# Row numbers of list copies loaded by rounds and ahead, empty tiles written later, seven whole slots in front

## The chip, the core and the metric

The kernel runs on one core of a Trainium2 chip. The core has five engines that run their own instruction streams and wait for each other through semaphores: TensorE (PE, matmuls, and its weight loads PEld), VectorE (DVE), ScalarE (ACT), GpSimd (POOL) and SyncE (SP, which here issues DMAs and loads registers). Sixteen DMA engines move data. The metric is the device time of one execution in microseconds (us), the median of several.

## The reference

The input is 8192 tokens of width 128 (128 sequences of 64). Each token goes through a causal cross attention and then a mixture of eight experts with two chosen, beside one shared expert:

```python
x = x + xattn(layernorm(x), ctx_1024, ctx_1024)      # causal softmax attention, one head
xt = layernorm(x).reshape(-1, 128)
logits = xt @ gate_w.T
_, idx = top_k(logits + beta, 2)                     # two of eight experts
probs = sigmoid(take_along_axis(logits, idx))
c = zeros(B, 8).at[arange(B)[:, None], idx].add(probs)
h = silu(einsum('bh,ehm->bem', xt, gate_proj_w)) * einsum('bh,ehm->bem', xt, up_proj_w)
combined = einsum('beh,be->bh', einsum('bem,emh->beh', h, down_proj_w), c)
x = x + combined + shared_expert(xt)                 # the same form, one expert, M = 256
```

## The kernel before, in words

**First part, to about 176 us.** Sixteen groups of 512 tokens go through attention, the router and the shared expert. Each token is given a slot by its pair of experts (28 pairs) and its row (128 values, its number, two weights) is scattered to DRAM (`sorted_rows`). The sum so far goes to `out`.

**Second part: the chosen experts.** The sorted rows are cut in tiles of 128 rows. A *whole* tile holds tokens of one pair of experts only: one slot runs both experts on it. What is left over of each pair, less than a tile, is put together by lists: the left-overs that share their lower expert make the *lower* lists, and the same rows, ordered anew, make lists by their higher expert. So a left-over row is worked on twice: in a lower tile with the lower expert, which makes a *partial* result, and later in a higher (upper) tile with the higher expert, whose result is added to the partial one. There are 33 tiles of each kind (`ENTRIES`), worked on two at a time in 17 dual slots (`DUALS`), and 37 whole tiles (`FULL`). The order of the slots is a list (line 73): `HEAD` whole ones, the 17 lower duals, `MID` whole ones, the 17 higher duals, the rest of the whole ones.

**What each engine does in the second part.**
- PE, per slot i: gate and up matmuls of slot i (L1795), the transpose of slot i + 2 (L1771), the down matmuls of slot i - 1 (L1814). Whatever its transposes wait for stops it as a whole.
- DVE: the product t_hid (L1372), the copy of the transposed tile (L1363), the weighted output (t_out, L1399; partial results L1388; higher tiles L1391). Ahead of the slots it makes the tables: which rows the lower tiles gather (`gather_rows`), the tables of entries (`entry_tables`), the rows that the lists' parts come from (`source_rows`).
- POOL: a gather for every lower tile (L610) and an indirect DMA that adds every finished tile of 128 rows to `out` (L626). In its program the first `HEAD` adds stand between the gathers 9 and following.
- SP: everything else that moves. It loads the tiles (`load_tile`; 20 buffers, `NR`), and stores each partial tile to `listed_rows` (`store_part`, L399), loading further tiles between. When all are stored, it puts the higher lists together by 28 copies within DRAM (`copy_part`, L427): list l has l + 1 parts, and part r + 1 may only be copied when part r has landed, since a copy moves a whole tile's rows and its tail is overwritten by the next. The order `parts` takes four lists at a time. Behind these stand 7 padding tiles at the lists' ends (`pad_list`, L434), 6 empty tiles (L502), and then the loads of the higher tiles (L390).

The addresses of these DMAs are known only on the chip. SP reads them from tables in SBUF into registers (`row_numbers`, L416, shown as TENSOR_LOAD), up to four values at a time, and reckons with them (the ISA and MOVE rows of L427). In `copy_part` the values still missing are loaded right before the copy. Since the lists of a round come in falling order, each copy finds its own missing, and there is a pair of loads ahead of every copy.

Of the kernel before, what the change touches and what calls it, by code (L numbers as in the profile page):

```python
# [13 lines left out]
P = 128  # L14
# [9 lines left out]
def build(nc, x, ctx_in, ctx_cols, gate_w, beta, gate_proj, up_proj, down_proj, shared_gate, shared_up,  # L24
# [9 lines left out]
    G = N // GN  # L34
# [34 lines left out]
    HEAD, MID = 6, 14  # L69
# [11 lines left out]
    with ExitStack() as ctx:  # L81
# [200 lines left out]
        numbered = range(HEAD + ENTRIES + 1, HEAD + ENTRIES + 1 + PADS)  # L282
# [53 lines left out]
        BEHIND = 4  # L336

# [22 lines left out]
        def sync_program(e):  # L360
# [59 lines left out]

            def copy_part(r, l):
                if (r, l) not in part_at:
                    some = [m for m in (range(l, LISTS) if l >= LISTS // 2 else range(l, LISTS // 2)) if m >= r]
                    for k, at in ((0, part_from), (1, part_at)):
                        at.update(zip([(r, m) for m in some], row_numbers(part_row[0:1, k, r, l:l + len(some)], LISTED - P)))
                e.wait_ge(s_listed[l], listed(l, r))
                e.dma_start(listed_at(part_at[r, l], 16), listed_at(part_from[r, l], 16)).then_inc(s_listed[l], 16)  # L427
# [47 lines left out]
            for n in range(HEAD):  # L475
                load_tile(n)
                if n in (2, HEAD - 1):
                    store(G - 2 + n // (HEAD - 1))
            e.wait_ge(s_none_out, 16)
            e.dma_start(listed_rows[ENTRIES * P:HIGHER, :], blank[:, 0:2].rearrange("p c w -> p (c w)")).then_inc(s_none_out, 16)  # L480
# [4 lines left out]
            for n in partial:  # L485
                store_part(n)
                while loaded <= n - BEHIND + NR and order[slot_with[loaded]][0] != 2:
                    load_tile(loaded)
                    loaded += 1
# [4 lines left out]
            e.wait_ge(s_part_row, 3)  # L494
# [4 lines left out]
            for l in sorted(range(LISTS), key=lambda l: parts.index((l, l))):  # L499
                pad_list(l)  # L500
            for j in range(NONES):
                e.dma_start(listed_rows[NONE + j * P:NONE + (j + 1) * P, :], spare[:, (LISTS + j) * ROW:(LISTS + j) * ROW + WIDE]).then_inc(s_none_out, 16)  # L502
            for l in range(LISTS):
                e.wait_ge(s_listed[l], listed(l, l + 2))
            e.wait_ge(s_none_out, 16 * (2 + NONES))
            for n in range(loaded, TILES):
                load_tile(n)

        def gpsimd_program(e):
# [91 lines left out]
            def gather(j):  # L601
                n = partial[j]
                if j == 0:
                    for g in range(G - RR, G):
                        e.wait_ge(s_scattered[g % RR], scatters(g))
                e.wait_ge(s_t_in[n % NI], 16 * (n // NI + 1))
                e.wait_ge(s_gather_row, 1 if j < EARLY else 2)
                if j >= NG:
                    e.wait_ge(s_gathered[j % NG], 16 * (j // NG))
                e.indirect_dma_start(  # L610
                    tile_in[:, n % NR, 0:ROW], None, sorted_rows[0:STEP, :],
                    bass.IndirectOffsetOnAxis(ap=gather_row[:, j:j + 1], axis=0), bounds_check=STEP - 1, oob_is_err=False).then_inc(s_gathered[j % NG], 16)
# [426 lines left out]
        def vector_program(e):  # L1039
# [550 lines left out]
            sum_up(15)  # L1590
            gather_rows(slice(0, EARLY), 0)
            entry_tables()
            source_rows()
            gather_rows(slice(EARLY, ENTRIES), 3)
            for i in range(WORK + 1):
                if i < WORK:
                    tile_hidden(i)
                if i + 2 < WORK:
                    copy_tile_T(i + 2)
                if i >= 1:  # L1600
                    tile_out(i - 1)
                if i == 2:
# [496 lines left out]
```

## Time and profile before

| | |
|---|---|
| median of 3 runs | 433.54 us (433.46 to 434.06) |
| the profiled execution | 435.22 us, its span 433.1 us |
| PE busy | 367.3 us, 85% of the span |
| POOL busy | 270.9 us, 63% |
| DVE busy | 266.6 us, 62% |
| ACT busy | 242.3 us, 56% |

The span is what the trace covers; the time of the execution is a little more. A share of busy time is a mean over both parts of the kernel, so the stretches have to be looked at one by one. In the chain of waits, each line is what the next one had to wait for; "SPq" is SP's instruction queue, in which register loads and DMA issues stand with their own duration.

### The profile page before, as it was taken

What the parts mean: (1) busy time and instruction counts of PE and PEld (TensorE: products, weight loads), DVE (VectorE), ACT (ScalarE), POOL (GpSimd) and SP (SyncE); (2) the same over time, 40 slices, a digit from 0 to 9 for tenths busy, and PEclk for the clock granted to TensorE, in tenths of its full rate; (3) what the DMA queues carried; (4) which work ended last, traced back from release to release, by engine and by line L of the source; (5) the groups of instructions that cost most, each with busy time, mean ns of one, the idle gap of its engine ahead of it and who ended that gap; (6) DMA issues with size and microseconds to landing.
All of it is one profiled execution on the core that took longest, in us unless ns stands there. A gap on an engine that the chain in (4) does not pass through costs nothing.

```text
span 433.1 us, 10950 instructions
## 1 busy us (share of the span) xinstructions
PE 367.3 (85%) x3165; PEld 305.9 (71%) x3165; DVE 266.6 (62%) x1142; ACT 242.3 (56%) x575; POOL 270.9 (63%) x320
## 2 busy tenths in 40 slices
PE   8888999999999988899699999900049999999990
PEld 3445666766666546799699999900049999999990
DVE  5878899899987879865345555500016555555550
ACT  3697889888897533565255565510005556665530
POOL 7658888886888771478774045500013888888884
PEclk9999999999999999999799999975559999999996
DMA  7963338782321123413587644532537566554332
GB/s 241 353 194 121 124 130 253 243 281 87 106 81 63 64 69 105 108 26 63 122 210 194 145 87 89 101 78 77 186 103 166 84 110 94 70 80 48 34 38 24
DMA packets 49323, 52.54 MB, mean 121 GB/s; under 512 B 7033, under 2 KB 37761, under 8 KB 48817
## 3 DMA queue, kind: packets, MB, share of 16 engines
q1 hardware_dynamic: 36080, 41.67, 32.1%
q0 software_dynamic: 13184, 10.17, 16.4%
q8 instruction: 27, 0.44, 0.4%
q14 instruction: 32, 0.25, 0.2%
HBM read 31.22 MB, written 25.28 MB: 130 GB/s over the span
## 4 chain that ended last, share of the span: by engine, by line
PE 22%; SPq 12%; POOL 12%; issue 12%; DMA 5%; DVE 3%; ACT 0%; POOLq 0%; ACTq 0%; DVEq 0%
PE gu_pair L1795 12%; POOL out L626 8%; SPq L416 7%; PE bank L1814 6%; SPq L427 4%; DMA tile_in<-sorted_rows,gather_row 2%; PE bank L1771 2%; POOL tile_in L610 1%; POOL sorted_rows L572 1%; DMA listed_rows<-x_sb 1%; DMA out<-t_out,tile_in 1%; SPq L434 1%; DMA listed_rows<-tile_in 1%; SPq L502 1%; DMA tile_in<-listed_rows 0%
## 5 line engine op out<-in xcount | busy, mean ns | idle before, releaser
L626 POOL DMA_INDIRECT out<-t_out,tile_in x70 | 109.3, 1561 | 95.7 <-DVE t_out L1399 75.6
L1795 PE MATMUL gu_pair<-tile_T,W_slot 128*128 128x128 f32 x1120 | 139.2, 278 | 0.5 <-ACT tile_T L880 0.5
L1795 PEld LDWEIGHTS gu_pair<-tile_T,W_slot 128*128 128x128 f32 x1120 | 133.4, 195 | 0.7 <-issue 0.7
L901 ACT ACTIVATE t_silu<-gu_pair 128x512 f32<-128x512 f32 (+1 forms) x71 | 41.9, 590 | 123.8 <-PE gu_pair L1795 121.3
L1372 DVE SCALAR_TENSOR_TENSOR t_hid<-t_silu,gu_pair 128x512 f32<-128x512 f32 (+1 forms) x71 | 48.2, 679 | 79.6 <-ACT t_silu L901 38.2
L891 ACT ACTIVATE W_slot<-W 128x512 f32 x140 | 80.0, 621 | 9.7 <-issue 5.2
L572 POOL DMA_INDIRECT sorted_rows<-rows,slot x64 | 64.6, 1010 | 20.6 <-issue 18.3
L1814 PE MATMUL bank<-W_down,t_hid 128*128 x560 | 76.1, 280 | 1.3 <-DVE t_hid L1372 1.3
L1814 PEld LDWEIGHTS bank<-W_down,t_hid 128*128 128x128 f32 x560 | 69.8, 196 | 1.8 <-issue 1.7
L1771 PE MATMUL bank<-ident,tile_in 128*128 128x128 f32 x103 | 23.3, 279 | 41.5 <-DMA tile_in<-listed_rows 37.9
L1363 DVE COPY tile_T<-bank 128x128 f32<-128x128 f32 (+1 forms) x69 | 23.8, 345 | 41.3 <-PE bank L1771 41.3
L610 POOL DMA_INDIRECT tile_in<-sorted_rows,gather_row x33 | 33.2, 1007 | 24.8 <-DMA tile_in<-sorted_rows 16.2
L1771 PEld LDWEIGHTS bank<-ident,tile_in 128*128 128x128 f32 x103 | 13.8, 146 | 42.1 <-DMA tile_in<-listed_rows 38.1
L1726 PE MATMUL bank<-xn_T,shared_gu 128*128 128x512 f32 x64 | 32.7, 606 | 1.4 <-ACT silu_g L876 1.4
L1738 PEld LDWEIGHTS bank<-shared_dn,hid 128*128 128x128 f32 x256 | 29.8, 192 | 5.3 <-issue 5.3
L1717 PE MATMUL bank<-xn_T,shared_gu 128*128 128x512 f32 x64 | 33.5, 610 | 0.0
L812 ACT ACTIVATE rows<-x,shift,rstd 128x128 f32<-128x128 f32 x64 | 26.4, 483 | 12.3 <-POOL shift L538 12.3
L1738 PE MATMUL bank<-shared_dn,hid 128*128 128x128 f32 x256 | 31.4, 276 | 1.0 <-DVE hid L1178 1.0
L533 POOL TENSOR_TENSOR rstd<-var_eps,minus_half 128x8 f32<-128x8 f32 (+1 forms) x19 | 28.0, 1473 | 1.4
L1178 DVE TENSOR_TENSOR hid<-silu_g,bank 128x512 f32<-128x512 f32 x32 | 21.4, 675 | 0.8 <-issue 0.6
L821 ACT ACTIVATE xn<-x_sb,shift,rstd 128x128 f32<-128x128 f32 x44 | 18.5, 482 | 5.6 <-POOL shift L538 5.5
L838 ACT ACTIVATE probs<-gu_pair,neg_max 128x64 f32<-128x64 f32 x64 | 19.2, 314 | 1.4 <-DVE neg_max L1080 1.2
(172 smaller groups left out, 492.9 us busy)
## 6 DMA issues: line engine op xcount, KB each, us to landing
tile_in<-sorted_rows SPq DMA_DIRECT2D x70, 65.5 KB
listed_rows<-tile_in SPq DMA_DIRECT2D x33, 131.0 KB, 2.5
tile_in<-listed_rows SPq DMA_DIRECT2D x33, 131.0 KB
x_sb<-x SPq DMA_DIRECT2D x16, 256.0 KB, 4.2
c_T<-ctx_cols SPq DMA_DIRECT2D x16, 256.0 KB, 3.3
c_sb<-ctx SPq DMA_DIRECT2D x16, 256.0 KB, 4.1
out<-acc SPq DMA_DIRECT2D x16, 256.0 KB, 3.2
listed_rows<-listed_rows SPq DMA_DIRECT2D x28, 131.0 KB, 2.4
```

Source lines behind the costliest of these rows:

```text
L572: e.indirect_dma_start(sorted_rows, bass.IndirectOffsetOnAxis(ap=slot[:, g % RR, i:i + 1], axis=0), rows[:, g % RR, i, :], None).then_inc( ...
L610: e.indirect_dma_start(tile_in[:, n % NR, 0:ROW], None, sorted_rows[0:STEP, :], bass.IndirectOffsetOnAxis(ap=gather_row[:, j:j + 1], axis= ...
L626: e.indirect_dma_start(out_flat, bass.IndirectOffsetOnAxis(ap=tile_in[:, n % NR, ID:ID + 1].bitcast(I32), axis=0), t_out[:, out_of[n] % NO ...
L891: r = e.activation(W_slot[:, i % TX, h], W[:, bass.ds(experts[i][h] * WN, WN)], ACT.Copy)
L901: e.activation(t_silu[:, 0:n * M], gate_up_pair[i % 2][0][:, 0:n * M], ACT.Silu).then_inc(s_t_silu, 1)
L1372: e.scalar_tensor_tensor(out=t_hid[:, i % 2, 0:n * M], in0=t_silu[:, 0:n * M], scalar=0.5, in1=gate_up_pair[i % 2][1][:, 0:n * M], op0=ALU ...
L1717: e.matmul((G0, G1)[m], shared_gu[:, 0, m * P:(m + 1) * P], xn2_T[:, g % RT], start=True, stop=True).then_inc(s_gate[m], 1)
L1726: e.matmul((U0, G0)[m], shared_gu[:, 1, m * P:(m + 1) * P], xn2_T[:, g % RT], start=True, stop=True).then_inc(s_up[m], 1)
L1738: r = e.matmul(Y[:, i * D:(i + 1) * D], hid[:, g % 2, m, i * P:(i + 1) * P], shared_dn[:, m], start=(m == 0), stop=(m == MC - 1), skip_gro ...
L1771: r = e.transpose(tile_pair[i % 2][:, h * P:(h + 1) * P], tile_in[:, n % NR, 0:D], ident[:])
L1795: r = e.matmul(bank[:, c:c + P], W_slot[:, i % TX, h, at:at + P], tile_T[:, i % TX, tile], start=True, stop=True, skip_group_check=True)
L1814: r = e.matmul(y, t_hid[:, i % 2, c:c + P], W_down[:, bass.ds(experts[i][h] * DN + m * D, D)], start=(m == 0), stop=(m == MC - 1), skip_gr ...
```

## The change

1. `find_parts(r)` loads all row numbers of round r (from and to) in loads of up to four, and `copy_part` calls it if they are missing. For rounds 0 to 3 (`PRE`) it is called earlier, in the loop that stores the partial tiles, behind the 20th, 24th, 28th and 32nd store.
2. The empty tiles are written behind the loads of the first eight higher tiles, and waited for eight tiles later.
3. `HEAD` is 7 in place of 6, so 16 whole slots stand at the end, not 17; the numbered tiles, whose buffers give the padding its row numbers, are again the tiles in buffers 0 to 12 and are now the first 13 of the 14 whole tiles in the middle, not the last 13.
4. DVE writes the tables of entries ahead of the first gather rows, and makes the gather rows in portions of 9, 9 and 15 tiles, the second and third between the first slots, where it was 9 and 24 ahead of them. `source_rows` moves with them.
5. The store of the last group and the blank tile are issued behind the first 20 tile loads.

```diff
--- before.py
+++ after.py
@@ -66,7 +66,7 @@
     DN = MC * D
     assert T == 64 and D == P and M == 2 * P and E == 8
 
-    HEAD, MID = 6, 14
+    HEAD, MID = 7, 14
     assert PADS < MID and HEAD + MID < FULL
     lowers, highers = [(1, d) for d in range(DUALS)], [(2, d) for d in range(DUALS)]
     wholes = [(0, p) for p in range(FULL)]
@@ -279,7 +279,7 @@
         NA, NI, NG, NS = 14, 6, 4, 4
         partial = [n for n in range(TILES) if order[slot_with[n]][0] == 1]
         out_of = {n: o for o, n in enumerate(n for n in range(TILES) if n not in partial)}
-        numbered = range(HEAD + ENTRIES + 1, HEAD + ENTRIES + 1 + PADS)
+        numbered = range(HEAD + ENTRIES, HEAD + ENTRIES + PADS)
         assert numbered[0] % NR == 0 and numbered[-1] < HEAD + ENTRIES + MID and len(partial) == ENTRIES
         EARLY = 9
 
@@ -334,6 +334,7 @@
         CONSTS = 18
         PAIR_STEPS = 14
         BEHIND = 4
+        PRE = 4
 
         def scatters(g):
 
@@ -418,11 +419,15 @@
                     skip_runtime_bounds_check_because="the tables hold rows that a list begins at or was filled from")
                 return v
 
+            def find_parts(r):
+                for k, at in ((0, part_from), (1, part_at)):
+                    for l in range(r, LISTS, 4):
+                        some = range(l, min(l + 4, LISTS))
+                        at.update(zip([(r, m) for m in some], row_numbers(part_row[0:1, k, r, l:l + len(some)], LISTED - P)))
+
             def copy_part(r, l):
                 if (r, l) not in part_at:
-                    some = [m for m in (range(l, LISTS) if l >= LISTS // 2 else range(l, LISTS // 2)) if m >= r]
-                    for k, at in ((0, part_from), (1, part_at)):
-                        at.update(zip([(r, m) for m in some], row_numbers(part_row[0:1, k, r, l:l + len(some)], LISTED - P)))
+                    find_parts(r)
                 e.wait_ge(s_listed[l], listed(l, r))
                 e.dma_start(listed_at(part_at[r, l], 16), listed_at(part_from[r, l], 16)).then_inc(s_listed[l], 16)
 
@@ -474,16 +479,20 @@
                                 down_proj.rearrange("e (c p) h -> p e c h", c=MC)).then_inc(s_experts_in, 16)
             for n in range(HEAD):
                 load_tile(n)
-                if n in (2, HEAD - 1):
-                    store(G - 2 + n // (HEAD - 1))
-            e.wait_ge(s_none_out, 16)
-            e.dma_start(listed_rows[ENTRIES * P:HIGHER, :], blank[:, 0:2].rearrange("p c w -> p (c w)")).then_inc(s_none_out, 16)
+                if n == 2:
+                    store(G - 2)
             loaded = HEAD
             while loaded < NR:
                 load_tile(loaded)
                 loaded += 1
-            for n in partial:
+            store(G - 1)
+            e.wait_ge(s_none_out, 16)
+            e.dma_start(listed_rows[ENTRIES * P:HIGHER, :], blank[:, 0:2].rearrange("p c w -> p (c w)")).then_inc(s_none_out, 16)
+            e.wait_ge(s_part_row, 3)
+            for s, n in enumerate(partial):
                 store_part(n)
+                if s % 4 == 3 and 4 <= s // 4 < 4 + PRE:
+                    find_parts(s // 4 - 4)
                 while loaded <= n - BEHIND + NR and order[slot_with[loaded]][0] != 2:
                     load_tile(loaded)
                     loaded += 1
@@ -491,19 +500,22 @@
             for n in partial[-NS:]:
                 wait_done(e, n)
             e.wait_ge(s_none_out, 32)
-            e.wait_ge(s_part_row, 3)
             for r, l in parts:
                 copy_part(r, l)
             e.wait_ge(s_padding, 2)
             e.wait_ge(s_pad_row, 1)
             for l in sorted(range(LISTS), key=lambda l: parts.index((l, l))):
                 pad_list(l)
+            for l in range(LISTS):
+                e.wait_ge(s_listed[l], listed(l, l + 2))
+            while entries(slot_with[loaded])[0] < 8:
+                load_tile(loaded)
+                loaded += 1
             for j in range(NONES):
                 e.dma_start(listed_rows[NONE + j * P:NONE + (j + 1) * P, :], spare[:, (LISTS + j) * ROW:(LISTS + j) * ROW + WIDE]).then_inc(s_none_out, 16)
-            for l in range(LISTS):
-                e.wait_ge(s_listed[l], listed(l, l + 2))
-            e.wait_ge(s_none_out, 16 * (2 + NONES))
             for n in range(loaded, TILES):
+                if n == loaded + 8:
+                    e.wait_ge(s_none_out, 16 * (2 + NONES))
                 load_tile(n)
 
         def gpsimd_program(e):
@@ -604,7 +616,7 @@
                     for g in range(G - RR, G):
                         e.wait_ge(s_scattered[g % RR], scatters(g))
                 e.wait_ge(s_t_in[n % NI], 16 * (n // NI + 1))
-                e.wait_ge(s_gather_row, 1 if j < EARLY else 2)
+                e.wait_ge(s_gather_row, min(j // EARLY + 1, 3))
                 if j >= NG:
                     e.wait_ge(s_gathered[j % NG], 16 * (j // NG))
                 e.indirect_dma_start(
@@ -1588,17 +1600,20 @@
             list_tables_of_entries()
             jumps()
             sum_up(15)
+            entry_tables()
             gather_rows(slice(0, EARLY), 0)
-            entry_tables()
-            source_rows()
-            gather_rows(slice(EARLY, ENTRIES), 3)
             for i in range(WORK + 1):
                 if i < WORK:
                     tile_hidden(i)
                 if i + 2 < WORK:
                     copy_tile_T(i + 2)
+                if i == 0:
+                    gather_rows(slice(EARLY, 2 * EARLY), 3)
+                    source_rows()
                 if i >= 1:
                     tile_out(i - 1)
+                if i == 1:
+                    gather_rows(slice(2 * EARLY, ENTRIES), 6)
                 if i == 2:
                     clear_padding()
                 if i == HEAD + DUALS + 1:
```

**SP, the copies.** Before, the first two rounds' inner copies (listed_rows to listed_rows; part_row is the table of row numbers, s_listed6 the semaphore of list 6):

```order
L416 TENSOR_LOAD part_row x2
L427 ISA [waits s_listed6]
L427 DMA listed_rows<-listed_rows 16x2096
L416 TENSOR_LOAD part_row x2
L427 ISA [waits s_listed5]
L427 DMA listed_rows<-listed_rows 16x2096
L416 TENSOR_LOAD part_row x2
L427 ISA [waits s_listed4]
L427 DMA listed_rows<-listed_rows 16x2096
L416 TENSOR_LOAD part_row x2
L427 ISA [waits s_listed3]
L427 DMA listed_rows<-listed_rows 16x2096
```

The same place now:

```order
L432 ISA [waits s_listed4]
L432 DMA listed_rows<-listed_rows 16x2096
L432 ISA [waits s_listed3]
L432 DMA listed_rows<-listed_rows 16x2096
L432 ISA [waits s_listed6]
L432 DMA listed_rows<-listed_rows 16x2096
L432 ISA [waits s_listed5]
L432 DMA listed_rows<-listed_rows 16x2096
L432 ISA [waits s_listed4]
L432 DMA listed_rows<-listed_rows 16x2096
L432 ISA [waits s_listed3]
L432 DMA listed_rows<-listed_rows 16x2096
```

The loads of part_row are gone between these copies; every copy stands right behind the other, and only its list's semaphore is between.

**SP, the storing of partial tiles** (L399 and L400 are the store, L392 and L393 the load of another tile). Before, around the 20th partial tile:

```order
L392 ISA [waits s_t_in0,s_part_out0]
L392 DMA tile_in<-sorted_rows 128x131
L399 DMA listed_rows<-tile_in 128x262 [waits s_part_out1,s_t_out]
L392 ISA [waits s_t_in1,s_part_out1]
L392 DMA tile_in<-sorted_rows 128x131
L399 DMA listed_rows<-tile_in 128x262 [waits s_part_out2,s_t_out]
L392 ISA [waits s_t_in2,s_part_out2]
L392 DMA tile_in<-sorted_rows 128x131
L399 DMA listed_rows<-tile_in 128x262 [waits s_part_out3,s_t_out]
L416 TENSOR_LOAD slot_row [waits s_t_in3,s_part_out3]
L392 ISA
L392 DMA tile_in<-sorted_rows 128x131
```

Now, with the 20th store in the fifth row:

```order
L400 DMA listed_rows<-tile_in 128x262 [waits s_part_out2,s_t_out]
L417 TENSOR_LOAD slot_row [waits s_t_in5,s_part_out2]
L393 ISA
L393 DMA tile_in<-sorted_rows 128x131
L400 DMA listed_rows<-tile_in 128x262 [waits s_part_out3,s_t_out]
L417 TENSOR_LOAD part_row x4
L393 ISA [waits s_t_in0,s_part_out3]
L393 DMA tile_in<-sorted_rows 128x131
L400 DMA listed_rows<-tile_in 128x262 [waits s_part_out0,s_t_out]
L393 ISA [waits s_t_in1,s_part_out0]
L393 DMA tile_in<-sorted_rows 128x131
L400 DMA listed_rows<-tile_in 128x262 [waits s_part_out1,s_t_out]
```

Four loads of part_row stand behind the store; the tile load and all stores that follow are queued behind them.

**POOL, the adds to the output around the first higher tile.** Before:

```order
L626 DMA out<-t_out,tile_in 8192x128 [waits s_t_added3,s_t_out]
L626 DMA out<-t_out,tile_in 8192x128 [waits s_t_added4,s_t_out]
L626 DMA out<-t_out,tile_in 8192x128 [waits s_t_added5,s_t_out]
L626 DMA out<-t_out,tile_in 8192x128 [waits s_t_added0,s_t_added13,s_t_added1,s_t_added12,s_t_added2,s_t_added11,s_t_added3,s_t_added10,s_t_added4,s_t_added9,s_t_added5,s_t_added8,s_t_added6,s_t_added7,s_t_out]
L626 DMA out<-t_out,tile_in 8192x128 [waits s_t_added7,s_t_out]
L626 DMA out<-t_out,tile_in 8192x128 [waits s_t_added8,s_t_out]
```

Now:

```order
L638 DMA out<-t_out,tile_in 8192x128 [waits s_t_added4,s_t_out]
L638 DMA out<-t_out,tile_in 8192x128 [waits s_t_added5,s_t_out]
L638 DMA out<-t_out,tile_in 8192x128 [waits s_t_added6,s_t_out]
L638 DMA out<-t_out,tile_in 8192x128 [waits s_t_added0,s_t_added13,s_t_added1,s_t_added12,s_t_added2,s_t_added11,s_t_added3,s_t_added10,s_t_added4,s_t_added9,s_t_added5,s_t_added8,s_t_added7,s_t_out]
L638 DMA out<-t_out,tile_in 8192x128 [waits s_t_added8,s_t_out]
L638 DMA out<-t_out,tile_in 8192x128 [waits s_t_added9,s_t_out]
```

The first higher tile's add still waits for all the numbered tiles' adds, but s_t_added6, which belongs to the last whole tile of the middle, is no longer among them.

## Rows read from the trace of the kernel before

**Rows 1.** The page, the span in 40 equal slices, tenths busy and granted clock.

```profile
PE   8888999999999988899699999900049999999990
PEclk9999999999999999999799999975559999999996
```

**Rows 2.** Busy time by stretches of the span; the columns are in the first row.

```profile
core 0: us, PE busy (x) PEld busy (x) DVE busy (x) ACT busy (x) POOL busy (x), PEclk, DMA share, GB/s
212.30:218.00 5.70, 5.66 (x27) 5.70 (x28) 1.03 (x3) 1.46 (x3) 3.97 (x4) 0.51 0.73 189
281.80:319.70 37.90, 0.00 (x0) 0.02 (x1) 0.69 (x1) 1.15 (x2) 0.80 (x1) 0.56 0.37 108
306.00:312.00 6.00, 0.00 (x0) 0.00 (x0) 0.00 (x0) 0.00 (x0) 0.00 (x0) 0.50 0.66 224
```

**Rows 3.** The chain of waits, 244 to 325 us: start, duration, what.

```profile
250.64 2.34 DMA listed_rows<-tile_in
...
253.19 0.28 SPq L416
...
254.77 0.47 SPq L416
...
256.65 0.68 SPq L416
...
258.85 0.86 SPq L416
259.73 0.30 SPq L416
...
303.93 0.52 SPq L427
...
309.16 0.33 SPq L434
...
312.01 3.51 DMA listed_rows<-x_sb
315.79 0.86 SPq L416
...
319.71 0.66 PE bank L1771 x2
```

**Rows 4.** The copies' line, L427: durations in ns (min/median/max), landing in us.

```profile
L427 SPq DMA_DIRECT2D listed_rows<-listed_rows x28: 520/521/699, 254.0 to 303.9; - x28
...
DMA to landing us min/median/max: 2.3/2.4/2.9
```

**Rows 5.** The register loads' line, L416, 226 to 250 us.

```profile
L416 SPq TENSOR_LOAD <-slot_row x3: 301/301/313, 232.8 to 244.2; - x3
```

**Rows 6.** Timeline of DVE, then SP: start, duration, engine, line, operation.

```profile
230.84 0.61 DVE L1388 TENSOR_SCALAR tile_in<-bank,tile_in 128x128 f32<-128x128 f32 x2
...
246.52 0.42 SPq L399 DMA_DIRECT2D listed_rows<-tile_in  x1
...
247.60 0.40 SPq L399 DMA_DIRECT2D listed_rows<-tile_in  x1
```

**Rows 7.** Timeline of PE and POOL where PE waits early; idle time in brackets.

```profile
179.79 1.15 PE L1814 MATMUL bank<-W_down,t_hid 128*128 x8 [1.29 <-DVE t_hid L1372]
...
206.40 1.03 POOL L610 DMA_INDIRECT tile_in<-sorted_rows,gather_row  x1 [0.32 <-issue]
...
209.62 1.04 POOL L610 DMA_INDIRECT tile_in<-sorted_rows,gather_row  x1 [0.31 <-issue]
...
212.34 0.66 PE L1771 MATMUL bank<-ident,tile_in 128*128 128x128 f32 x2 [3.54 <-issue]
```

**Rows 8.** Timeline of POOL and DVE, from PE's restart to the end.

```profile
326.88 1.56 POOL L626 DMA_INDIRECT out<-t_out,tile_in  x1 [2.20 <-DVE t_out L1399]
329.78 1.55 POOL L626 DMA_INDIRECT out<-t_out,tile_in  x1 [1.34 <-DVE t_out L1399]
...
331.67 0.61 DVE L1391 SCALAR_TENSOR_TENSOR t_out<-bank,tile_in 128x128 f32<-128x128 f32 x2
...
334.70 1.56 POOL L626 DMA_INDIRECT out<-t_out,tile_in  x1 [3.37 <-DMA out<-t_out,tile_in]
336.56 1.55 POOL L626 DMA_INDIRECT out<-t_out,tile_in  x1 [0.30 <-issue]
...
425.93 1.57 POOL L626 DMA_INDIRECT out<-t_out,tile_in  x1 [0.30 <-issue]
```

## The prediction, made before the changed kernel had run

> **What bounds the kernel now.** I read the page's slices first, then the stretches, then the chain of waits, then single engines. In the slices [rows 1] TensorE is at 6 to 9 tenths or more everywhere but in four slices past the middle, three of them with the digit 0 (and in the last slice). The table of stretches [rows 2] puts that hole at 281.8 to 319.7 us: 37.9 us in which TensorE does nothing. The chain of waits through it [rows 3] is one engine's work, SyncE's: the last partial tile lands at 252.98 (250.64 + 2.34), then 28 copies go out one after the other until 304.45 (303.93 + 0.52), then 7 padding tiles until 309.49, 6 empty tiles until 312, the last of these lands at 315.5, SyncE loads row numbers at 315.79, the first tiles of the second half of the pairs come in, and TensorE goes on at 319.71. The 14 whole slots in between cover only the first 29 us of it. Behind the hole the end is GpSimd's: from 334.70 its adds to the output start every 1.86 us, up to 425.93 [rows 8], while TensorE's last slot ends at about 422.
>
> Is SyncE waiting in that chain, or issuing? A copy lands 2.4 us after its issue [rows 4], and it is followed by three copies of other lists before its successor, so it had landed long before. From SyncE's wake at 253.19 to 304.45 are 51.3 us; the copies' own part is 0.52 of issue and 0.27 around it, 0.79 x 28 = 22.1. The other 29 us are 56 loads of row numbers. So the bound is instruction time on SyncE.
>
> **What a load of row numbers costs.** The rows give a pattern. One value takes 0.28, two 0.47, three 0.68, four 0.86, but the second load of four, at 259.73, takes 0.30 [rows 3]. Counting in the table, that one begins at element 52 (49 + 3), the slow one at element 3; the three loads of four in the stretch of pairs, at multiples of four too, take 0.30 [rows 5]. I take 0.30 for four values that begin at a multiple of four, and 0.27 + 0.20 for each value after the first otherwise. The Trainium skill (Runtime: NRT & Kernel Launch, the preamble breakdown) says that register loads cost about 200 ns a register even in bulk. The trace agrees for the unaligned ones and not for the aligned ones; by the page alone the loads moved ahead (44 values) would be 8.8 us in place of the 8.0 below, and the forecast 0.8 later.
>
> **The change, term by term (us).**
>
> *a. The row numbers leave the chain.* Rounds 0 to 3 are loaded earlier. The first 16 copies then have nothing before them but the issue (4 x 0.79 = 3.16 a round) and their predecessor: 0.52 + 2.4 + 0.2 to wake + 0.23 to the next issue = 3.35 a round, so landing now sets the pace, by a little. Rounds 4, 5 and 6 of the order still load before their first copy, 1.40, 1.00 and 0.60 (three, two and one unaligned values, twice). The first copies of the steps are at 0, 3.35, 6.7, 10.05, then 10.05 + 3.16 + 1.40 = 14.6, 14.6 + 3.16 + 1.0 = 18.8, 22.5; the last is out at 25.7. With 0.2 from wake to first issue: 25.9 in place of 51.3, so -25.4. Four copies are now in flight together where there were one or two, and some run beside the whole slots' loads and adds. The landings of before go from 2.3 to 2.9 [rows 4]; 2.9 throughout would add 1.5. I take +1.0. The upper bound is in the rivals.
>
> *b. Loading ahead is not free.* The loads stand in the loop that stores the partial tiles, and that loop has little slack. One turn (store, next tile's load) takes 1.06 when SyncE doesn't wait (246.52, 247.60 and on) [rows 6]; four turns of the last fifteen also load four aligned numbers, about 0.42 each. TensorE hands over a pair every 2.9, so a pair of turns leaves 0.8, or 0.4. What is put in, from s = 19 on: round 0, 2.64 (0.30 + 0.67 + 0.88 + 0.67 and gaps); round 1, 2.24; round 2, 1.84; round 3, 1.30; together 8.0. From the pair ready at 230.84 [rows 6], s = 18: 13 turns of 1.06, one of 0.53, 4 x 0.42 and 8.0 are 24.0, so the last partial tile is stored at 255.0 where it was 250.0: +5.0. Lower bound +2 (if the turns are shorter when nothing is waited for), upper +9 (all loads unaligned, 10.4, and a turn of 1.2). Behind this SyncE work the tiles of the whole slots are queued; they are loaded 16 tiles ahead, so their being 5 late reaches nobody but VectorE's copy of the padding's numbers, about 1 us, inside the hole.
>
> *c. The seventh whole slot and the gathers.* One slot more ahead of the pairs is +2.79. VectorE writes the entry tables first and splits the gather rows: before, TensorE waited 1.29 for the first t_hid [rows 7], held up by the 24-entry portion; now that portion comes in pieces of about 1.9 and 2.6 between slots. The first wait goes, a part comes back at slots 2 and 3: -0.9. Then GpSimd: TensorE stood 3.54 at 212.34 for the gather issued at 209.62, whose period had been 3.2 with an add between gathers [rows 7]; after it the clock was at the lower level (0.51 from 212.3 to 218) [rows 2], which cost about 3 more, 6.5 in all. After the change the gathers start 1.1 earlier and are wanted 1.9 later, but seven adds lie between them in place of six (+1.9), and the 21st tile, for which the first partial tile must be stored, is wanted by gather 13 in place of 14 (about +1.4). I get stalls of 2.0, 1.7 and 0.9, 4.6 in all, which may or may not bring the clock down: -0.9 against before, with a range from -2 to +1. Sum of c: +1.0, range -0.5 to +3.
>
> *d. The empty tiles later.* The wait is now for the padding tiles' landing. Six issues, 2.5, go, and the landing behind 13 writes in a row, 3.51 [rows 3], should be near 2.9: -3.1 (range -2.5 to -4). They return behind eight loaded tiles: 3 us of SyncE while TensorE has 11.6 us of tiles in hand, so 0. Had that cover gone it would be +3.
>
> *e. Behind the hole.* One whole slot less: GpSimd issues 49 adds where there were 50, -1.86. And the first of the upper adds waits until the numbered tiles' adds have landed. Before, the last of these was the last whole slot's (issued 329.78, so the next was at 334.70) [rows 8]; now it is the one before, issued 2.9 earlier, and the first upper tile's t_out (332.0 of before) comes last: 2.6 earlier. Sum -4.4. TensorE's own end moves 2.79 earlier, so GpSimd stays last by about 2. Bounds -2.8 to -4.9.
>
> **Sum.** Restart of TensorE: 319.7 + 1.0 + 5.0 - 24.4 - 3.1 = 298.2. Behind it 113.4 - 4.4 = 109.0. Span 407.2 in place of 433.1, -25.9. The profiled execution took 435.2, so it would be 409.3; the median of the runs shown is 433.54, so 407.6. The hole would be about 14 us where it was 38.
>
> **Rivals.**
>
> *1. Landing, not issue, sets the copies (chance 0.17, 416).* If four copies of 131 KB in flight land in 4 us and more, a step is about 5.1, six of them and the last round 34, +8 on my 26.7. For it: the copies' load is doubled, and in parts of the hole the DMA queues were already at 0.37 [rows 2]. Against: 13 writes of the same size at 0.5 us spacing landed in 3.5. The Trainium skill (DMA: Bandwidth & Descriptors, Latency and other measured facts) says that HBM access is 0.2 us on average and 2 us at high load, which speaks for this rival; the trace shows no landing of a copy over 2.9.
>
> *2. SyncE's slack swallows the loads (0.13, 403).* If most of the 8.0 lies in time SyncE waited anyway, b is +1 and the kernel 403. For it: SyncE does wait for t_out in these turns. Against: 8.0 in 15 turns is more than their slack of about 0.3 a turn.
>
> *3. SyncE falls further behind, and the pairs stall (0.10, 414).* b at +9, and the low clock coming back in c, +3.
>
> *4. The loads are still at the copies (0.03, 430).* If the registers didn't hold 44 values the loads would stay. The instruction order shows none there, so little.
>
> *5. The copies throttle each other: slower than before (0.03, 448).* If copies in flight share one path and a round of four takes four landings, 4 x 2.4 = 9.6, the seven rounds take 67 in place of 51.3; with the other terms (-1.5) the end is 14 later, 448. It decides from a round of 7.5 us on, a landing of 6.6. The stretch from 306 to 312, 224 GB/s [rows 2], speaks against it.
>
> **Chances.** My forecast 0.54. Its own range is 403 to 412; with rivals 1 to 3 taken in, 401 to 417. A change of 0.2% (0.9 us) is what can be told from none. Faster 0.96, the same 0.01, slower 0.03.
>
> **What would show it.** In the chain after the change: no loads between the first 16 copies, first to last copy about 26 to 27 us (b and a apart: last partial stored about 256 on a start moved by 1.0; if at 251, rival 2). Copies' landing in the rows of their line: 2.4 to 2.9, or over 3.5 for rival 1. TensorE's hole about 14 us, from 284 to 298. GpSimd's first upper add right behind its t_out and 1.86 a step from there. I am wrong if the chain between the last partial tile and TensorE's restart is over 50 us, or if the pairs' stretch grows by more than 3.

## The result, and the profile after

The changed kernel takes 412.44 us (median of 8 runs, 411.76 to 414.15) against 433.93 (433.46 to 435.34) for the kernel before in the same runs. The ratio is 0.9507, with a 95% interval of 0.9486 to 0.9528: 21.5 us, or 4.9%, faster. The forecast was 407.6 with a range of 401 to 417. The time is in the range and in the direction, and the gain is 4.4 us smaller than the 25.9 of the sum. It is 0.4 us above the own forecast's range (403 to 412), and inside the wider one only.

The profiled execution has a span of 410.8 us. The slices of its page, to be read beside [rows 1]:

```profile
PE   8998999999999988899969999899069999999990
PEclk9999999999999999999987999999669999999996
```

The three empty slices past the middle have become one, and the clock is low for two slices in place of four. The chain of waits through the hole (start, duration, what), to be read beside [rows 3]:

```profile
261.85 1.91 DMA listed_rows<-tile_in
...
263.95 0.07 SPq L432
264.19 0.69 SPq L432
...
277.07 0.67 SPq L417
277.77 0.81 SPq L417
...
289.47 0.52 SPq L432
290.10 0.87 SPq L417
...
294.19 0.33 SPq L439
294.70 2.21 DMA listed_rows<-x_sb
297.03 0.86 SPq L417
298.08 2.14 DMA tile_in<-listed_rows
...
301.00 0.66 PE bank L1786 x2
```

From SyncE's wake (263.95) to the end of the last copy's issue (289.99) are 26.0 us where it was 51.3. The only loads (L417) between copies are those of rounds 4 to 6. The step from the last padding tile's issue (294.52) to the next row load (297.03) is 2.5 where it was 6.3. TensorE's restart is at 301.00, not 319.71. But the chain begins late: the last partial tile's store starts moving at 261.85, where it was 250.64. The shorter copies and the shorter step are what the change is for; the late start is its price, and it is larger than I had it.

Step by step, in the numbers of the two traces (us):

| term | forecast | measured | from |
|---|---|---|---|
| pairs' end, last partial result (c) | +1.0 | +3.9 | 249.65, now 253.51 |
| last partial store behind it (b) | +5.0 | +7.9 | 250.0, now 261.8 |
| landing of that store | 0 | -1.0 | 3.2 from issue to wake, now 2.15 |
| 28 copies (a) | -24.4 | -25.2 | 51.3, now 26.0 |
| padding tiles' issues | 0 | -0.5 | 5.04, now 4.53 |
| empty tiles (d) | -3.1 | -3.8 | 6.3, now 2.5 |
| restart of TensorE | -21.5 | -18.7 | 319.71, now 301.00 |
| behind it (e) | -4.4 | -3.6 | 113.4, now 109.8 |
| span | -25.9 | -22.3 | 433.1, now 410.8 |

**Where SyncE falls behind.** SyncE's timeline in the loop of partial stores, first the end of round 0's loads, then the last stores (compare [rows 6]):

```profile
236.85 0.38 SPq L400 DMA_DIRECT2D listed_rows<-tile_in  x1
240.31 0.33 SPq L393 DMA_DIRECT2D tile_in<-sorted_rows  x1
240.74 1.53 SPq L400 DMA_DIRECT2D listed_rows<-tile_in  x1
242.50 0.33 SPq L393 DMA_DIRECT2D tile_in<-sorted_rows  x1
...
245.38 0.38 SPq L400 DMA_DIRECT2D listed_rows<-tile_in  x1
248.46 0.33 SPq L393 DMA_DIRECT2D tile_in<-sorted_rows  x1
...
259.89 2.30 SPq L400 DMA_DIRECT2D listed_rows<-tile_in  x2
```

```profile
233.76 0.61 DVE L1400 TENSOR_SCALAR tile_in<-bank,tile_in 128x128 f32<-128x128 f32 x2 [0.17 <-PE bank L1829]
...
253.51 0.34 DVE L1400 TENSOR_SCALAR tile_in<-bank,tile_in 128x128 f32<-128x128 f32 x1
```

A store and the next tile load are normally 0.6 apart; across the loads of round 0 they are 3.46 apart, across round 1's 3.08. VectorE has the last partial result at 253.85, and the last store goes out at 261.8 (the x2 of the last row are the last two stores, with round 3's loads between them).

**Why TensorE's pairs end later.** GpSimd, then TensorE, where the ring of 20 tile buffers first comes round (compare [rows 7]):

```profile
199.44 1.57 POOL L638 DMA_INDIRECT out<-t_out,tile_in  x1 [0.30 <-issue]
204.56 1.05 POOL L622 DMA_INDIRECT tile_in<-sorted_rows,gather_row  x1 [3.55 <-DMA tile_in<-sorted_rows]
```

```profile
213.84 0.66 PE L1786 MATMUL bank<-ident,tile_in 128*128 128x128 f32 x2 [3.48 <-issue]
...
223.51 0.41 PE L1786 MATMUL bank<-ident,tile_in 128*128 128x128 f32 x2 [0.81 <-issue]
```

Gather 13 (the 14th) waits 3.55 us for the load of its tile, number 20. The gathers queued behind it go out later too, and TensorE stands for 3.48 until 213.84, about as long as before; but there no gather up to that stall waited over 0.32, and it is the adds that stand between the gathers. Its granted clock is then 0.50 from 214 to 219.5, the lower of its two levels. SyncE stays behind after this: between 219 and 235 six more gathers wait 0.8 to 1.4 for their tile, and TensorE waits twice more, 0.81 and 0.40.

**The end.** GpSimd's adds, to be read beside [rows 8]:

```profile
311.15 1.57 POOL L638 DMA_INDIRECT out<-t_out,tile_in  x1 [1.33 <-DVE t_out L1411]
313.66 1.57 POOL L638 DMA_INDIRECT out<-t_out,tile_in  x1 [0.94 <-DVE t_out L1403]
...
403.66 1.59 POOL L638 DMA_INDIRECT out<-t_out,tile_in  x1 [0.30 <-DMA out<-t_out,tile_in]
```

The first upper tile's add now waits for its t_out alone, 0.94 behind the add before, where it waited 3.37 for a landing. GpSimd is the last engine, as before.

### The profile page after: what moved, and what is told of

Same layout as the page of the kernel before. It is cut to its first block, busy times and chain, and to the rows that moved or that the text cites. A ratio compares the mean times of both kernels' runs of the same rounds, so it can differ in the third digit from the quotient of the medians.

```text
span 410.8 us, 10920 instructions
## 1 busy us (share of the span) xinstructions
PE 368.1 (90%) x3165; PEld 306.3 (75%) x3165; DVE 266.4 (65%) x1146; ACT 242.1 (59%) x575; POOL 272.0 (66%) x320
## 4 chain that ended last, share of the span: by engine, by line
PE 29%; POOL 11%; issue 10%; SPq 6%; DMA 5%; DVE 3%; ACT 1%; POOLq 0%; DVEq 0%; ACTq 0%
PE gu_pair L1810 16%; POOL out L638 8%; PE bank L1829 8%; SPq L432 3%; PE bank L1786 2%; SPq L417 2%; DMA listed_rows<-listed_rows 2%; POOL sorted_rows L584 1%; PE bank L1753 1%; DMA out<-t_out,tile_in 1%; DMA tile_in<-sorted_rows 1%; DMA tile_in<-sorted_rows,gather_row 1%; SPq L439 1%; DMA listed_rows<-x_sb 1%; DMA tile_in<-listed_rows 1%
```

## The experiments

All are run with the kernel before beside them, four runs each; ratios are to it. Restarts, holes and ends of pairs are read from one execution each. Part 5 of the change was not tried by itself. "Changed" stands for the changed kernel, 412.44 and 0.9507 [0.9486, 0.9528].

**e1. The row numbers loaded where SyncE has nothing to do.** In the changed kernel SyncE waits 17.3 us for the first partial result, and the table is ready before that.

```diff
             e.wait_ge(s_part_row, 3)
+            for r in range(4):
+                find_parts(r)
             for s, n in enumerate(partial):
                 store_part(n)
-                if s % 4 == 3 and 4 <= s // 4 < 4 + PRE:
-                    find_parts(s // 4 - 4)
```

> The changed kernel with the row numbers of rounds 0 to 3 loaded in SyncE's wait ahead of the first partial store (it waits 17.3 us there for t_out), not in the loop of stores. Own theory: the loads put SyncE behind in that loop, so the last partial store comes about 7 us earlier, TensorE's hole shrinks from 13.3 to about 6, and the time is 405 (404 to 407). Rival (SyncE is late for the gathers' and DMA issues' sake, the loads lie in slack): 411 to 412.4.

Measured: 407.79 us, 0.9383 [0.9343, 0.9423], 4.6 us less than changed. The last partial tile moves at 255.17, not 261.85, 6.7 earlier, and TensorE restarts at 296.83:

```profile
255.17 2.69 DMA listed_rows<-tile_in
...
289.51 3.24 DMA listed_rows<-x_sb
```

```profile
296.83 0.66 PE L1786 MATMUL bank<-ident,tile_in 128*128 128x128 f32 x2 [11.15 <-DMA tile_in<-listed_rows]
```

TensorE's pairs end where they did (253.56, 253.51), so the loads in the loop did make SyncE late: 6.7 of the 7.9 are theirs, and the rival falls. The own theory missed too, by a little: it had 404 to 407. Only 4.2 of the 6.7 reach the restart. The rest is in three rows: the last partial tile lands in 2.69 (1.91), the copies take 26.6 (25.8), the last padding tile lands in 3.24 (2.21). The chain now runs more beside the whole slots' loads and adds. That this neighbourhood makes the landings longer is likely, but wasn't isolated.

**e2. Tiles 20 to 22 loaded ahead of the first partial store.**

```diff
+            for _ in range(3):
+                load_tile(loaded)
+                loaded += 1
             for s, n in enumerate(partial):
```

> The changed kernel with tiles 20 to 22 loaded ahead of the first partial store. Own theory: gather 13 waited 3.55 us for tile 20, which SyncE loads only behind that store, and TensorE's stall of 3.48 with the low clock behind it follows from it; now the stalls are 0.3 and about 1.6, the pairs end 4 to 5 us earlier and the time is 408 (407 to 410). Rival (GpSimd's seven adds between the gathers make the stall, whatever the load): stall of 3 or more stays, 412.

Measured: 410.78 us, 0.946 [0.9434, 0.9486]. TensorE's waits in the pairs:

```profile
211.14 0.41 PE L1789 MATMUL bank<-ident,tile_in 128*128 128x128 f32 x2 [0.50 <-issue]
215.56 0.41 PE L1789 MATMUL bank<-ident,tile_in 128*128 128x128 f32 x2 [1.25 <-issue]
220.17 0.41 PE L1789 MATMUL bank<-ident,tile_in 128*128 128x128 f32 x2 [1.44 <-issue]
224.04 0.41 PE L1789 MATMUL bank<-ident,tile_in 128*128 128x128 f32 x2 [0.70 <-issue]
```

The stall of 3.48 is gone and no wait is over 1.44; the granted clock is 1.00 all through 205 to 225, and the pairs end at 250.07 where it was 253.51. Other traces agree. With seven slots in front TensorE's longest wait there is 2.8 to 3.5 in five kernels that load tile 20 late (changed, e1, e4, e6, e7), and 1.4 to 1.6 in three that load it early (e2, e3, e8). So with seven in front the late load makes the stall. With six in front it stays at 3.1 to 3.3 even with the tiles loaded early (e10 to e12). What goes is the one long wait and the low clock behind it, not the sum of the waits: that is 3.9 to 5.8 in the three and 4.7 to 6.4 in the five. In the time e2 is worth less than I expected, 1.7 us where I had 4.4, outside my range of 407 to 410, and the intervals touch. The trace flatters it: the profiled execution is the fastest of the four (407.8, the others 410.4 to 412.0), at a span of 406.0, and what the others lost isn't seen.

**e3. Both.**

> Both edits, the loads of rounds 0 to 3 and tiles 20 to 22 ahead of the first partial store. Own theory: they are independent and add up, -7.5 and -4.5, 400.5 (399 to 403), with a hole of about 6. Rival (the hole is used up, TensorE's slots set the restart, or the tile loads now come late behind the register loads): 404 and more.

Measured: 404.92 us, 0.9322 [0.929, 0.9355]; restart at 293.07, a hole of 9.9. The gains 4.6 and 1.7 add up to 6.3, against 7.5 measured, which four runs each can't tell apart: nothing speaks against their being independent. The time itself missed my range of 399 to 403 and lies in the rival's, though not for the rival's reason, as the hole isn't used up. Each size was overrated.

**e4. Nothing loaded ahead; each round's numbers before its first copy.**

```diff
-                if s % 4 == 3 and 4 <= s // 4 < 4 + PRE:
-                    find_parts(s // 4 - 4)
```

> The changed kernel with no round loaded ahead: each round's numbers are loaded right before its first copy. Own theory: 8.8 us of loads come back into the chain, less 0.6 that overlaps the wait for landing, and the 7 to 8 us that SyncE is late in the loop go: 412 to 414, as the changed kernel. So grouping by rounds gives the gain, loading ahead in that loop nothing. Rival (the loop's slack hides the loads): 419 to 421.

Measured: 416.18 us, 0.9582 [0.9544, 0.962]. It lies between the two theories: 3.7 slower than changed. The last partial tile moves at 256.15, 5.7 earlier than in changed, and the restart is at 304.55, 3.5 later. The copies, in e4 and then in changed (start of the first, time to the end of the last):

```profile
261.77 31.37 SPq L432 DMA_DIRECT2D listed_rows<-listed_rows  x28
```

```profile
264.19 25.80 SPq L432 DMA_DIRECT2D listed_rows<-listed_rows  x28
```

From that tile's landing to the last copy's end the chain is 8.2 longer, as the own theory had it. The other half came out smaller: 5.7 us earlier in place of 7 to 8. But TensorE's pairs end 1.7 later in this trace (255.18), though nothing was changed ahead of them; behind their end SyncE is 7.4 less late. So most of the 8.8 us of loads was paid in the loop, 6.7 by e1 and 5.7 to 7.4 here, and 1 to 3 us were hidden in its slack. "Loading ahead there is worth nothing" was wrong; it is worth 3.7, and loading in the wait (e1) 8.4.

**e5. Six whole slots in front.** The numbered tiles are again the last 13 of the middle (not in the cut below).

```diff
-    HEAD, MID = 7, 14
+    HEAD, MID = 6, 14
```

> The changed kernel with HEAD 6 as before (the numbered tiles are again the last 13 of the middle); all else as changed. Own theory: the pairs start and end 2.8 us earlier, but six adds in front, the first partial store at its old place and one more whole slot at the end take it back (the add's wait for the last whole tile, 2.6, and one add, 1.9): 411 to 413, so the seventh slot in front is worth about nothing. Rival (it moves work off the end for nothing in front): 415 to 417.

Measured: 410.59 us, 0.9457 [0.9434, 0.9479], 1.9 less than changed. TensorE restarts 5.6 earlier (295.38), and the end behind it is 113.6 in place of 109.8. The first upper add waits for the last whole tile's add again:

```profile
305.84 1.55 POOL L638 DMA_INDIRECT out<-t_out,tile_in  x1 [1.34 <-DVE t_out L1411]
310.59 1.56 POOL L638 DMA_INDIRECT out<-t_out,tile_in  x1 [3.20 <-DMA out<-t_out,tile_in]
```

So the seventh slot costs more in front (5.6) than it gives at the end (3.8). The rival, that it gives a few us, falls; my 411 to 413, that it is worth nothing, was just missed as well. A part of the 3.8 is GpSimd's step between adds. It is 1.86 in the kernels with six slots in front and 1.875 in those with seven, in every trace of this record; why is open.

**e6. The gather rows as before.** The entry tables behind the first 9, the other 24 ahead of the first slot.

> The changed kernel with the gather rows made as before: 9 first, then entry tables, source rows and 24 more ahead of the first slot. Own theory: TensorE's early wait of 1.3 comes back, the first slots and with them the first partial store are 1 us later (less what the portions cost at slots 2 and 3), and all behind follows: 413 to 413.5. Rival (the early wait is hidden by the gathers' stall at 214): 412.4.

Measured: 414.1 us, 0.9544 [0.9517, 0.9571]. TensorE's early wait is back:

```profile
179.55 1.15 PE L1826 MATMUL bank<-W_down,t_hid 128*128 x8 [1.20 <-DVE t_hid L1384]
```

and the first pair's transposes come 0.8 later (190.70, where it was 189.87). The pairs end 1.2 later (254.67) and the restart is at 301.90, 0.9 later, but ends of pairs differ by that much between kernels that are alike up to there (252.65 in e7, 253.51 in changed, 255.18 in e4). The medians differ by 1.7, and the intervals overlap by a little. That the portions' gain isn't hidden by the gathers is likely, about 1 us, and not clear of the noise; in the time I had 413 to 413.5.

**e7. The empty tiles back in front of the upper tiles' loads.**

> The changed kernel with the six empty tiles written and waited for ahead of the upper tiles' loads, as before. Own theory: the step from last padding issue to the loads of upper tiles goes from 2.5 back to 6.3, 416 (415.5 to 417). Rival (landing only, the issues were hidden): 413.5 to 414.

Measured: 416.57 us, 0.9607 [0.9583, 0.9632], 4.1 slower than changed, as the own theory had it (3.6). The step from the last padding tile's issue to the next row load is 6.0, where it was 2.5. The restart is at 303.40, only 2.4 later, since in this execution the last partial tile moved 1.9 earlier (259.90).

**e8. Three more whole slots in the middle, on e3.** `BEHIND` 3 lets tiles be loaded 17 ahead.

```diff
-    HEAD, MID = 7, 14
+    HEAD, MID = 7, 17
...
-        BEHIND = 4
+        BEHIND = 3
```

> The version with both early loads and 17 whole slots in the middle in place of 14 (tiles loaded 17 ahead, not 16). Own theory: TensorE's remaining hole of 9.9 us holds three more whole slots of 2.8, the hole goes to about 1.5, the restart stays, and the end, which GpSimd's adds set at 1.875 each, loses three: 399 (398 to 401). Rival (the loads and adds of three more tiles beside the copies delay the restart by as much): 403 to 405.

Measured: 402.69 us, 0.9268 [0.9236, 0.9299], 2.2 less than e3. The hole is 4.16, and the restart has moved from 293.07 to 297.15. The end loses its adds, but the restart is 4.1 later: TensorE's pairs end 1.5 later (252.49), the last store stands 1.5 later behind them, and 1.1 is in the chain itself (the 28 copies take 26.9 in place of 26.0, and the last padding tile lands in 3.44 in place of 3.15). So the hole didn't simply take the three slots: my 398 to 401 was missed, and the rival's 403 to 405 as well, by 0.3. Its delay is there; that it comes from more tiles beside the copies is shown for 1.1 at most.

**e9. The kernel before, with the row numbers by rounds and in SyncE's wait, and nothing else.**

> The kernel before with one part of the change alone, and in another place: the row numbers loaded by rounds, rounds 0 to 3 in SyncE's wait ahead of the first partial store. Empty tiles, six slots in front and the gather rows are as before. Own theory: this part alone gives the copies' 25 us, nothing is paid in the loop, and restart comes 23 to 25 us earlier: 409.5 to 412, as fast as the whole change. Rival (the gain needs the other parts, or is lost to the landing of copies beside the whole slots): 415 or more.

Measured: 411.17 us, 0.9479 [0.9447, 0.9511]. The step from 28 copies with loads between to 28 without is there by itself: they take 26.2 where it was 50.4. This is the whole gain of the change from one of its parts:

```profile
L431 SPq DMA_DIRECT2D listed_rows<-listed_rows x28: 520/521/1051, 253.8 to 279.4; - x28
```

```profile
295.03 0.66 PE L1777 MATMUL bank<-ident,tile_in 128*128 128x128 f32 x2 [12.73 <-DMA tile_in<-listed_rows]
```

**e10. e3 with six whole slots in front.**

> The version with both early loads (404.9) and HEAD 6. Own theory: the seventh slot in front costs 1.8 here as it did beside the changed kernel (the last partial store 2.8 to 4 earlier, one add and the wait for the last whole tile's add, 4.4, at the end): 403 (402 to 404.5). Rival (its cost was tile 20's late load alone, which is gone here): 405 or more.

Measured: 404.07 us, 0.9311 [0.9283, 0.934]. Against e3 (0.9322 [0.929, 0.9355]) that is no difference that can be told. The restart is 4.5 earlier (288.54), the end 4.6 longer. The time is in my range (402 to 404.5), which the interval does not set apart from no gain at all. The seventh slot costs 1.9 where tile 20 is late (e5) and 0.9 here; that the difference is tile 20's is likely by the stalls under e2, but not clear of the noise.

**e11. e10 with 17 whole slots in the middle,** and `BEHIND` 3 as in e8.

> As the last, with 17 whole slots in the middle. Own theory: TensorE's hole, about 12 us here, takes the three slots without a later restart beyond the 2 to 4 us seen for seven in front: 400.5 (399 to 402). Rival (the DMAs of three more tiles beside the copies eat it all): 403.

Measured: 399.75 us, 0.9221 [0.9189, 0.9254]; restart 291.08, hole 3.81. As expected.

**e12. 16 in the middle, `BEHIND` 4, and the table of row numbers eight columns wide.** A cut of the edit:

```diff
-        part_row = sb("part_row", [1, 2, LISTS, LISTS], I32)
+        part_row = sb("part_row", [1, 2, LISTS, LISTS + 1], I32)
...
-                    for l in range(r, LISTS, 4):
-                        some = range(l, min(l + 4, LISTS))
+                    for l in (0, 4):
+                        some = range(l, l + 4)
+                        if r > some[-1] or r >= LISTS:
+                            continue
```

> As that, with 16 in the middle, and the table of row numbers widened to eight columns, so that every load of four begins at a multiple of four (three wanted values are loaded as four). Own theory: each aligned load of four is 0.3, 0.5 where it follows another; the loads of rounds 4 and 5 in the chain fall from 1.5 and 1.0 to about 0.8 each, 0.8 in all; 400.5 (399 to 402). Rival (four values cost 0.87 wherever they begin, what was short was something else): the loads in the trace take 0.87, the chain grows by 0.7.

Measured: 399.32 us, 0.9228 [0.9178, 0.9278], the same as e11. The loads' line between 183 and 200 us, of this kernel and then of e11 (ns, min/median/max):

```profile
L417 SPq TENSOR_LOAD <-part_row x16: 292/298/565, 183.9 to 189.1; - x16
```

```profile
L417 SPq TENSOR_LOAD <-part_row x14: 275/526/880, 183.6 to 191.0; - x14
```

Sixteen loads of four values, each aligned, take 0.30 apiece (one of them 0.57) and go out within 5.2 us. The fourteen of e11, four of them aligned fours and the rest unaligned or short, with 44 values in place of 64, go out within 7.4. The number of slots in the middle has no part in these loads, so the rule of the forecast is shown by the change of the table, and the rival falls. In the chain the six loads of rounds 4 to 6 take 0.30 each too. The gain of that, about 1 us, is below what these runs can tell.

## Why the prediction was right, and where it missed

**The bound (SyncE's instruction time) was read rightly.** With the loads gone the copies took 26.0 in place of 51.3 (forecast 25.9 and 1.0 of slower landing), and e9 shows that this part by itself makes 23 us. The copies' line after the change:

```profile
L432 SPq DMA_DIRECT2D listed_rows<-listed_rows x28: 520/520/694, 264.2 to 289.5; - x28
...
DMA to landing us min/median/max: 2.6/2.8/3.3
```

The landing rose from 2.4 to 2.8, as with 1.0 in the sum; rival 1, with 4 us, is out, and so is rival 5, which needed 6.6.

**Step b, loading ahead in the loop, was mis-sized: 5.0, and 7.9 measured.** The mechanism was right (e1: 6.7 of them go with the loads). What I had too small: the loads took 8.8 in place of 8.0, since the load behind each of the four quick ones was slower by 0.2 to 0.3 (0.89 for three values where I had 0.67, 1.07 for four); some stores' issues took 1.53 and 0.85 in place of 0.40; and SyncE came to the loop's middle 1.1 late already, because of c. Rival 2, that the slack swallows it, was right for 1 to 3 of the 8.8 (e1, e4). Rival 3 (b +9, the low clock back, c +3, 414) was nearer in both terms than my own +5 and +1, and had a chance of 0.10.

**Step c's gathers failed: forecast -0.9, measured about +2.** In front of the pairs c came out as forecast: the first pair's transposes come 1.7 later, the slot's 2.8 less 1.1. From there to the last partial result the trace before has 61.5 us and the one after 63.6. I had seen that tile 20 would be wanted by gather 13 and loaded behind a later store, but priced it at 1.4; the gather waited 3.55, TensorE stood 3.48 in place of 2.0, and its clock fell to the lower level, which I had left open. e2 takes the stall and the low clock away by loading the tile early; the waits that stay there (3.9 in sum, 4.7 in changed) are why it is worth 1.7 us and not more, as far as the traces show. The first wait of 1.3 did go, as forecast. With it the price of the seventh slot was misjudged: I had 2.8 in front against 4.5 at the end, a gain, and e5 has 5.6 against 3.8.

**Steps d and e held.** d: 3.8 against 3.1, and by e7 4.1 in the time. e: 3.6 against 4.4; the missing 0.8 is mostly GpSimd's step, 1.875 ((403.66 - 313.66)/48) in place of 1.862, over 48 steps 0.6.

The misses of b and c are both +2.9; the landing of the last store (1.0), the copies (0.8), the padding tiles (0.5) and the empty tiles (0.7) gave 3.0 back. That is why the restart is 2.8 later than forecast and not 5.8. The landing and the padding stood at nothing in my sum, so that the time stayed in the range is in part luck.

**What the experiments say of the change.** One part, in a better place, is worth all of it (e9 against changed). The empty tiles are worth 4.1 (e7) and the gather rows perhaps 1 to 1.7 (e6). The seventh slot costs 1.9 (e5) and loading in the loop in place of the wait 4.6 (e1). These roughly cancel. The best version here, e12 or e11, takes 399.3 to 399.8, 13 us less than changed.

## What to carry to other kernels

When one queue's chain bounds a stretch, sort its instructions in those that depend on the chain and those that don't, and move the latter to a place where that queue waits; look that place up in the waits of the queue (here 17 us, ahead of the first partial store), since in a busy loop most of it is paid all the same (here 6.7 of 8.8 us). A slot put in front of a phase also moves everything that is queued by number behind it: follow one full ring of buffers to the tile that is loaded late. And when a hole shrinks, recount the landings and copies beside it: e1 gave back 2.5 of its 6.7 us there.

## What the runs showed of the hardware

- A register load of four values from a table in SBUF takes 0.30 us where it begins at a multiple of four elements of the table, and 0.87 otherwise; one to three values take 0.27, 0.47 and 0.67. Behind a quick one, these slower ones took 0.2 to 0.3 more. The Trainium skill (Runtime: NRT & Kernel Launch, Instruction fetch mechanics) has about 200 ns a register, for registers loaded from HBM: the unaligned loads from SBUF agree with it, and e12's sixteen aligned ones, 0.30 for four, do not.
- A DMA of 131 KB within DRAM, issued in rows of four, lands in 2.8 us (2.4 with one to two in flight). In the experiments the median is 2.7 to 3.0; the longest is 3.3 to 4.3 (4.3 in e12, 4.2 in e11, e2 and e6), and what makes it was not found.
- SyncE's issue of a DMA is 0.33 to 0.42, and at times 1.5 and more without a wait named (1.53 above). What holds it then stays open.
